# Finishing the last unit of an attention layer tile by tile, with the early tiles normalised on GpSimd

**Profile.** The page is one execution under the profiler, slowest core; times in us unless marked ns, Lnnn a source line. Parts: engine busy times, 40 slices in busy tenths (PEclk is TensorE's granted clock), DMA queues, the critical chain, the costliest instruction groups (busy, mean ns, idle before and its releaser), DMA issues.

```text
span 2235.1 us, 37281 instructions
## 1 busy us (share of the span) xinstructions
PE 2126.6 (95%) x14616; PEld 1970.0 (88%) x14616; DVE 1890.4 (85%) x2371; ACT 1010.3 (45%) x1413; POOL 643.0 (29%) x525
## 2 busy tenths in 40 slices
PE   6888968999999999999999999999999999999996
PEld 6888967888998999899989999899989998999886
DVE  7999976989878888898788878888788878887887
ACT  4676762434443444344444444444434443444334
POOL 0333337757311242124211421142213321332000
PEclk9999989999999999999999999999999999999998
DMA  3434326544422332233223333233223323332211
GB/s 122 164 104 141 122 74 233 193 161 152 141 94 95 104 120 93 90 104 123 95 95 99 115 104 100 91 118 109 90 95 118 109 91 99 113 105 90 83 60 38
DMA packets 90365, 248.51 MB, mean 111 GB/s; under 512 B 10208, under 2 KB 34400, under 8 KB 88032
## 3 DMA queue, kind: packets, MB, share of 16 engines
q1 hardware_dynamic: 67456, 176.45, 24.0%
q0 software_dynamic: 20288, 68.17, 9.3%
q10 hardware_dynamic: 2464, 1.71, 0.2%
HBM read 208.54 MB, written 37.75 MB: 110 GB/s over the span
## 4 chain that ended last, share of the span: by engine, by line
PE 74%; DVE 6%; issue 2%; ACT 1%; POOL 0%; DVEq 0%; ACTq 0%
PE l_acc L969 10%; PE l_acc L971 10%; PE l_acc L970 10%; PE l_score L909 9%; PE l_score L908 9%; PE l_score L907 9%; PE l_extra L907 5%; PE l_extra L909 5%; PE l_extra L908 5%; DVE l_pt_lo L1081 1%; DVE l_ring L1171 1%; DVE x L1197 1%; DVE l_ring L1148 1%; PE l_extra L920 1%; PE l_extra L924 1%
## 5 line engine op out<-in xcount | busy, mean ns | idle before, releaser
L969 PE MATMUL l_acc<-l_vp_hi,l_pt_hi 128*128 128x258 f32 x2048 | 587.8, 287 | 23.5 <-DVE x L1197 22.7
L853 POOL TENSOR_TENSOR l_w_lo<-w_raw,l_w_hi 128x512 fp32r<-128x512 f32 x182 | 301.5, 1656 | 1031.8 <-ACT l_w_hi L997 1030.3
L971 PE MATMUL l_acc<-l_vp_hi,l_pt_lo 128*128 128x258 f32 x2048 | 580.4, 283 | 0.0
L970 PE MATMUL l_acc<-l_vp_lo,l_pt_hi 128*128 128x256 f32 x2048 | 578.0, 282 | 0.0
L1017 ACT ACTIVATE l_ring<-l_ring 128x1024 f32<-128x1024 f32 x164 | 174.0, 1061 | 541.2 <-DVE l_ring L1171 541.1
L969 PEld LDWEIGHTS l_acc<-l_vp_hi,l_pt_hi 128*128 128x128 f32 x2048 | 390.1, 190 | 29.7 <-issue 26.7
L907 PE MATMUL l_score<-l_qt_hi,l_kt_hi 128*128 128x512 f32 x1024 | 404.6, 395 | 4.7 <-DVE l_ring L1148 2.6
L909 PE MATMUL l_score<-l_qt_hi,l_kt_lo 128*128 128x512 f32 x1024 | 403.8, 394 | 0.0
L908 PE MATMUL l_score<-l_qt_lo,l_kt_hi 128*128 128x512 f32 x1024 | 403.7, 394 | 0.0
L970 PEld LDWEIGHTS l_acc<-l_vp_lo,l_pt_hi 128*128 128x128 f32 x2048 | 392.1, 191 | 1.6
L971 PEld LDWEIGHTS l_acc<-l_vp_hi,l_pt_lo 128*128 128x128 f32 x2048 | 390.3, 191 | 0.0
(11 more groups left out here) (183 smaller groups left out, 4243.9 us busy)
## 6 DMA issues: line engine op xcount, KB each, us to landing
l_bias_t<-bias_scratch SPq DMA_DIRECT2D x224, 512.0 KB, 3.3
l_adj_n<-in_adj_dram SPq DMA_DIRECT2D x8, 2048.0 KB, 7.8
at_scratch<-l_raw SPq DMA_DIRECT2D x64, 256.0 KB, 2.1
l_bias_t<-at_scratch SPq DMA_DIRECT2D x32, 512.0 KB, 3.8
bias_scratch<-l_bias_t POOLq DMA_DIRECT2D x32, 512.0 KB, 3.6
w_raw<-in_L_gnn_Wv_dram POOLq DMA_DIRECT2D x64, 256.0 KB, 3.3
w_raw<-in_L_gnn_Wq_dram POOLq DMA_DIRECT2D x62, 256.0 KB, 3.3
w_raw<-in_L_gnn_Wk_dram POOLq DMA_DIRECT2D x56, 256.0 KB, 3.3
```

What stands on the lines that cost most here:

```text
L853: nc.gpsimd.tensor_tensor(lo, w_raw_tile(w), hi.bitcast(f32), ALU.subtract).then_inc(w_lo_pool, 1)
L969: nc.tensor.matmul(acc[:, t, 0:VW], pt_hi[p % 2][:, rc, rows], v_hi, start=first, stop=False)
L970: nc.tensor.matmul(acc[:, t, 0:D], pt_hi[p % 2][:, rc, rows], v_lo, start=False, stop=False)
L971: last = nc.tensor.matmul(acc[:, t, 0:VW], pt_lo[p % 2][:, rc, rows], v_hi, start=False, stop=end)
```

**Old kernel.**

| | before |
|---|---|
| median of 3 runs | 2236.8 us (2236.39 to 2237.32) |
| profiled execution, own time | 2236.93 us |
| its span in the trace | 2235.1 us |
| mean granted TensorE clock | 0.986 of full speed |
| TensorE busy | 2126.6 us (95%) |
| VectorE busy | 1890.4 us (85%) |
| ScalarE busy | 1010.3 us (45%) |
| GpSimd busy | 643.0 us (29%) |

**Reference program.**

```python
q = (x @ Wq).reshape(h, n, d); k = (x @ Wk).reshape(h, n, d); v = (x @ Wv).reshape(h, n, d)
a = jnp.einsum('hnd,hmd->hnm', q, k) * d ** (-0.5)
a = a + spatial_encoding + edge_encoding
mask = spatial_encoding == 0.0
a = jax.nn.softmax(jnp.where(mask, -1000000.0, a), axis=-1)
a = jnp.where(mask, 0.0, a)
out = jnp.einsum('hnm,hmd->hnd', a, v).transpose(1, 0, 2).reshape(n, h * d) @ Wout
x = _layernorm(x + out)        # (x - mean) / sqrt(var + 1e-5)
```

**Change tried.** The last unit's products run tile by tile, each tile telling VectorE that it is done, and VectorE finishes each tile with its statistics. GpSimd takes the reciprocal root of the early tiles with a power of -0.5 and normalises them. ScalarE takes one square root of a junk value once the early variances are there. The stores wait for GpSimd's counter for the early tiles, and for VectorE's for the late.

```diff
@@ -755,7 +755,7 @@
         tile_max, col_max = sb("tile_max", [P, TPB]), sb("col_max", [P, TPB])
         floor, capped, masked_exp, masked_sum, den, rden = (
             sb(n, [P, NT]) for n in ("floor", "capped", "masked_exp", "masked_sum", "den", "rden"))
-        ref_mask = sb("ref_mask", [P, 1])
+        ref_mask, neg_half, junk = sb("ref_mask", [P, 1]), sb("neg_half", [P, NT]), sb("junk", [P, 1])
         stats, mv, rstd = sb("stats", [P, NT, 6]), sb("mv", [P, NT, 2]), sb("rstd", [P, 3, NT])
 
         score = ps("score", [P, RC, BANK])
@@ -780,6 +780,7 @@
         mask = wo_raw[:].bitcast(bf16).rearrange("p k (h q) -> p (k h) q", q=BANK)
 
         dve_tick, pool_tick = sem("dve_tick"), sem("pool_tick")
+        tile_done, pool_norm, early_normed = sem("tile_done"), sem("pool_norm"), sem("early_normed")
         pre_in, w_in = [sem(f"pre_in{i}") for i in range(PRE)], [sem(f"w_in{i}") for i in range(2)]
         w_hi_done, w_lo_pool, w_lo_dve = sem("w_hi_done"), sem("w_lo_pool"), sem("w_lo_dve")
         x1t_stored, xh_in, xh_hi_done, xh_split = sem("x1t_stored"), sem("xh_in"), sem("xh_hi_done"), sem("xh_split")
@@ -837,7 +838,11 @@
                 load(p)
             out_v = g["out"].rearrange("(rc p c) d -> p c rc d", rc=RC, p=P)
             for c in range(C):
-                sp.wait_ge(normed, RC * (c + 1))
+                tiles = RC * (c + 1)
+                if tiles <= len(EARLY):
+                    sp.wait_ge(early_normed, tiles)
+                else:
+                    sp.wait_ge(normed, tiles - len(EARLY))
                 sp.dma_start(out_v[:, c], y[:, c * RC:(c + 1) * RC, :]).then_inc(out_done, 16)
             sp.wait_ge(out_done, 16 * C)
 
@@ -898,6 +903,16 @@
                     pool.wait_ge(bias_added, HS)
                     pool.sem_inc(pool_tick)
                     pool.dma_start(wo_raw[:], g["wout"][(h + 1) * D:(h + 2) * D, :].rearrange("(k p) n -> p k n", p=P)).then_inc(wo_in, 16)
+
+            nc.gpsimd.memset(neg_half[:], -0.5).then_inc(pool_norm, 1)
+            cols = slice(EARLY[0], EARLY[-1] + 1)
+            pool.wait_ge(pool_norm, 1)
+            pool.wait_ge(var_done, 1)
+            nc.gpsimd.tensor_tensor(rstd[:, 2, cols], rstd[:, 0, cols], neg_half[:, cols], ALU.pow).then_inc(pool_norm, 1)
+            pool.wait_ge(pool_norm, 2)
+            for t in EARLY:
+                nc.gpsimd.tensor_scalar(y[:, t, :], y[:, t, :], mv[:, t, 0:1], rstd[:, 2, t:t + 1], ALU.subtract,
+                                        ALU.mult).then_inc(early_normed, 1)
             pool.wait_ge(xh_in, 16 * (HEADS - 1))
             pool.wait_ge(wo_in, 16 * (HEADS - 1))
 
@@ -955,21 +970,30 @@
                         last = three(score[:, rc, :], kt_hi[:, k, keys], kt_lo[:, k, keys], q_hi[:, k, :], q_lo[:, k, :], k == 0, k == KT - 1)
                 last.then_inc(scored, 1)
 
+            def product(p, c, rc, t):
+                rows = slice(t * P, (t + 1) * P)
+                first, end = c == 0 and rc == 0, c == C - 1 and rc == RC - 1
+                v_hi, v_lo = vp_hi[:, c * RC + rc, :], vp_lo[:, c * RC + rc, :]
+                nc.tensor.matmul(acc[:, t, 0:VW], pt_hi[p % 2][:, rc, rows], v_hi, start=first, stop=False)
+                nc.tensor.matmul(acc[:, t, 0:D], pt_hi[p % 2][:, rc, rows], v_lo, start=False, stop=False)
+                return nc.tensor.matmul(acc[:, t, 0:VW], pt_lo[p % 2][:, rc, rows], v_hi, start=False, stop=end)
+
             def attend(p):
                 u, c = divmod(p, C)
                 pe.wait_ge(pt_split, p + 1)
                 pe.wait_ge(x_free, at["vp", u // NB, c] + 1)
                 if c == 0 and u > 0:
                     pe.wait_ge(acc_free, u)
-                for rc in range(RC):
-                    first, end = c == 0 and rc == 0, c == C - 1 and rc == RC - 1
-                    v_hi, v_lo = vp_hi[:, c * RC + rc, :], vp_lo[:, c * RC + rc, :]
+                if p < PAIRS - 1:
+                    for rc in range(RC):
+                        for t in range(TPB):
+                            last = product(p, c, rc, t)
+                    last.then_inc(attended, 1)
+                else:
                     for t in range(TPB):
-                        rows = slice(t * P, (t + 1) * P)
-                        nc.tensor.matmul(acc[:, t, 0:VW], pt_hi[p % 2][:, rc, rows], v_hi, start=first, stop=False)
-                        nc.tensor.matmul(acc[:, t, 0:D], pt_hi[p % 2][:, rc, rows], v_lo, start=False, stop=False)
-                        last = nc.tensor.matmul(acc[:, t, 0:VW], pt_lo[p % 2][:, rc, rows], v_hi, start=False, stop=end)
-                last.then_inc(attended, 1)
+                        for rc in range(RC):
+                            last = product(p, c, rc, t)
+                        last.then_inc(tile_done, 1)
 
             for item in FIRST:
                 extra_product(item)
@@ -1072,7 +1096,8 @@
                     cols = slice((u - 1) % NB * TPB, ((u - 1) % NB + 1) * TPB)
                     act.wait_ge(capped_done, u)
                     nc.scalar.activation(masked_exp[:, cols], capped[:, cols], ACT.Exp, bias=ref_mask[:, 0:1]).then_inc(masked_exp_done, 1)
-            standard(EARLY, 1)
+            act.wait_ge(var_done, 1)
+            nc.scalar.activation(junk[:], rstd[:, 0, 0:1], ACT.Sqrt)
             standard(LATE, 2)
 
         @block.vector
@@ -1199,6 +1224,25 @@
                 last.then_inc(acc_free, 1)
 
             norms = 0
+
+            def finish_last():
+
+                nonlocal norms
+                u = UNITS - 1
+                for t in range(TPB):
+                    n = u % NB * TPB + t
+                    cols = slice(n, n + 1)
+                    dve.wait_ge(tile_done, t + 1)
+                    dve.wait_ge(den_step, 3 * u + 1 + 2 * t)
+                    nc.vector.tensor_tensor(den[:, cols], acc[:, t, D:D + 1], masked_sum[:, cols], ALU.add).then_inc(den_step, 1)
+                    dve.wait_ge(den_step, 3 * u + 2 + 2 * t)
+                    nc.vector.reciprocal(rden[:, cols], den[:, cols]).then_inc(den_step, 1)
+                    dve.wait_ge(den_step, 3 * u + 3 + 2 * t)
+                    dve.wait_ge(acc_free, u + t)
+                    nc.vector.scalar_tensor_tensor(out=y[:, n, :], in0=acc[:, t, 0:D], scalar=rden[:, cols],
+                                                   in1=y[:, n, :], op0=ALU.mult, op1=ALU.add).then_inc(acc_free, 1)
+                    dve.wait_ge(acc_free, u + t + 1)
+                    row_stats([n])
 
             def row_stats(tiles):
                 nonlocal norms
@@ -1284,12 +1328,9 @@
                     row_stats(EARLY[2 * k:2 * k + 2])
                 if k == 6:
                     row_moments(EARLY)
-            normalize(EARLY, 1)
-            take_output(UNITS - 1)
-            dve.wait_ge(acc_free, UNITS)
-            row_stats(LATE)
+            finish_last()
             row_moments(LATE)
-            normalize(LATE, 2)
+            normalize(LATE, 1)
 
 
 # ---- launch: one core; inputs and outputs as the reference has them ----
```

**Outcome.**

| | before | after |
|---|---|---|
| median of 20 runs | 2236.6 us (2234.66 to 2239.91) | 2240.43 us (2237.96 to 2242.76) |
| profiled execution, own time | 2236.93 us | 2240.12 us |
| its span | 2235.1 us | 2238.3 us |
| GpSimd busy | 643.0 us | 663.7 us |
| start of the early tiles' variances to the end of the span | 21.3 us | 24.2 us |

What follows compares the result with a forecast made beforehand. The prediction took VectorE, last to end in the final fifteen microseconds, as the bound: 2236.8 us, less 1.6 us for its earlier finish, plus 0.8 us for overlaps with GpSimd, gave 2236.0 us, range 2234.2 to 2238.8.

Steps and rivals of the forecast that it cites:

- the early work leaves the path when it leaves VectorE: Last fifteen microseconds: the early tiles' normalising, 3.96 us, leaves VectorE, which ends last there.
- The sum: Whole kernel: 2236.8 - 1.6 + 0.8 = 2236.0 us.
- 1.6 us off for VectorE: Last unit: four tiles of 1.3 us from 2223.0 end at 2228.2, 1.6 us before 2229.8.
- 0.8 us for overlaps: VectorE's last splits, awaited by TensorE: two or three overlaps with GpSimd give back about 0.8 us.
- The long case: Kernel end: slow power, twelve GpSimd tiles of about 1.1 us stretch VectorE's operations, hold last stores: about 2241.5 us.
- The row at hand: Steady part: GpSimd's 512-wide operation, 2.15 us beside a VectorE subtraction; half of it priced a tile at about 1.1 us.
- The load of ScalarE's table for the square root: Kernel end: behind ScalarE's last cast before, claimed hidden in either kernel.

**Why the prediction was wrong.**

The forecast was 2236.0 us, no change that can be told, in a range up to 2238.8 us, and the kernel took 2240.4 us against 2236.6 us before. **The main cause is GpSimd's normalising of the twelve early tiles: 16.5 us behind a power of 3.15 us, so that it ends 20.1 us behind the early variances (the moment at which VectorE writes the variances of those tiles), where VectorE's last tile had been ready after 18.7 us before the change.** With GpSimd normalising only six of the twelve and the other six left out, the ratio went from 1.0018 to 0.9993 and the tail, the part of the span behind the early variances, from 24.2 us to 20.1 us (21.3 us before). With GpSimd's part alone, and the last unit finished in one piece as before, the loss was there in full: 1.0015, and 24.1 us.

**The step that failed** is that the early work leaves the path when it leaves VectorE. The sum took 1.6 us off for VectorE, added 0.8 us for overlaps, and held no term for GpSimd's own duration. The long case, about 1.1 us a tile and a slow power, was put down as the strongest way to the other side, at 2241.5 us, and "slower by over 0.2%" had a chance of 0.07. In the main that case is what happened: 1.21 us the shortest tile, 1.38 us the mean, 3.15 us the power, and the last stores held back. Only VectorE's small operations were not stretched while it finished the last unit: a tile's output took 0.48 us and its statistics 0.43 us with GpSimd at work and, in the run with the early tiles back on VectorE, without. That the ratio, 1.0018, still falls within the 0.2% that had a chance of 0.89 is luck, not support: the path was another. The row at hand was a two-input subtraction on twice the width, 1.28 to 2.15 us, and half of the longest was the price of a tile in the long case. Measured without VectorE, the two-input subtraction on 128x256 takes 0.61 us, but the subtract-and-multiply with column scalars 1.22 us. On VectorE the same tile costs 0.33 us (3.96 us for twelve), so the move made 4 us of work into 16.5 us.

**Not all of the 20.1 us is GpSimd's own price.** An estimate from the same operations run at the kernel's start: 0.33 us from the early variances to the power's start, 2.3 us for the power, 0.1 us to the first tile, and twelve tiles of 1.22 us come to about 17.4 us. The other 2.7 us are the power (3.15 us) and the first and third tile (2.29 and 2.07 us), which all ran beside VectorE's last subtractions; the other ten tiles took 1.22 us each on average. That is more than the 1.46 us by which GpSimd ended later than VectorE had. No run took this overlap away by itself, so what it cost the whole kernel is not shown.

**The loss in parts**, all behind the early variances: GpSimd ends 1.46 us later than VectorE did (20.12 against 18.66 us), and from there to the end of the span it takes 4.12 us in place of 2.68 us, 1.44 us more, as three stores are still to be issued in place of one. Together 2.9 us. With the two stores of the late tiles issued ahead of the store of the last two early ones, 1.1 us of it came back (a tail of 23.1 us, ratio 1.0012). The Trainium skill, GPSIMD Engine Reference, section Engine selection, puts a one-input operation of GpSimd at "roughly line-rate" and a two-input one at about half of VectorE's speed. This case's runs show the other order: the one-input tile takes 1.22 us alone, and the two-input one 0.61 us.

**The power was not a separate cost.** With a multiplication in its place GpSimd's first step was 2.1 us shorter, and its last tile ended at the same distance, 20.14 us against 20.12 us, since its first tile then stood 4.21 us beside three subtractions of VectorE and its third 2.25 us beside a fourth.

**VectorE's gain was right in kind, 1.3 us in place of 1.6 us.** The forecast had VectorE's statistics of the last unit end 1.6 us earlier, as it no longer normalises the early tiles and takes the last unit tile by tile. The first tile of that unit was there at 2223.3, or 2223.0 with the 0.3 us by which the early variances came later, as forecast, and a tile took 1.36 us against the 1.3 us forecast. The last statistics ended 1.30 us earlier. But with the early tiles moved to GpSimd and the last unit finished in one piece, 1.05 us of that was there already; the finish by tiles added 0.25 us, as four tiles of 1.36 us are longer than one pass of 3.6 us and only their start is earlier. Without the move, with the early tiles back on VectorE, the finish by tiles cost 2.0 us in the trace's tail; the ratio, 1.0008 (0.9999 to 1.0017), does not tell it from no change.

**The 0.8 us that the forecast gave back on the way to TensorE did not occur; a cost came elsewhere.** The forecast had VectorE's last subtractions, for which TensorE waits, stretched beside GpSimd, as one of 1.72 us in place of 1.21 us was in a steady stretch before. But VectorE's splits (the subtractions that make the low part) took 1.22 to 1.23 us beside GpSimd, as before, and TensorE's last product was at the same distance within 0.1 us. It was GpSimd that waited: its first tile took 2.29 us and its third 2.07 us. VectorE paid later, on the late tiles: 2.21 us for normalising in place of 1.38 us, and 0.39 us in place of 0.17 us for their variance; with GpSimd done in time, in the run with six tiles on it, both were back at 1.38 and 0.17 us. So the waiting can fall on either engine. The Trainium skill, SBUF — State Buffer, section Who interferes with whom, states that the two engines have one pair of SBUF ports in common, that a VectorE operation with two SBUF inputs or in a two-port mode contends with GpSimd for it, and that the loser is blocked and does not share. The trace agrees as to the blocking: the 4.21 us tile of the run with a multiplication stood beside three VectorE subtractions of 1.21 to 1.23 us, none of them longer than usual.

**The load of ScalarE's table for the square root** came behind its last cast in both kernels, and the forecast called it hidden in both. After the change it was: it was over at 2222.15, and the late tiles' root began at 2229.80. Before, it was not quite hidden. VectorE had ended its last subtraction at 2221.77 and waited 0.30 us for the root behind the load:

```profile
2220.53 1.28 ACT L1045 ACT_TABLE_LOAD   x1
...
2222.07 0.23 DVE L1228 RECIPROCAL l_rstd<-l_rstd 128x12 f32<-128x12 f32 x1 [0.30 <-ACT l_rstd L1045]
```

What stays open: the medians differ by 3.8 us, and the tail of the two traces accounts for 2.9 us. The interval of the ratio, 1.0011 to 1.0025, is 2.5 to 5.6 us and holds both; the rest was not traced.

**What to carry to other kernels.**

Work that leaves the engine that ends last has to be priced on the engine that takes it, with its start, its waits beside other engines and its queue to the end: twelve tiles of 0.33 us on VectorE were twelve of 1.2 to 2.3 us on GpSimd, and no row of a like operation was at hand to price them. Look at which transfers are queued behind the last piece of work; the order of the stores alone was worth 1.1 us here. And finishing piece by piece only pays where the engine would otherwise wait: here it gave 0.25 us with VectorE free and cost 2.0 us with VectorE late.

**What the runs showed of the hardware.**

- GpSimd's subtract-and-multiply on 128x256 takes 1.22 us with column scalars and 1.07 us with constants, with VectorE idle; its two-input subtraction 0.61 us. Its power takes 0.55 us on one column and 2.3 us on twelve at the kernel's start, and 3.15 us on twelve in the changed kernel's end, beside VectorE.
- With a multiplication in place of the power, GpSimd's first tile stood 4.21 us beside three VectorE subtractions in a row that kept their 1.21 to 1.23 us, though it began 0.9 us before the second of them.
- The same point of the program, with the same work in front of it, came at different times: the early variances started between 2212.07 and 2216.59 in the seven traces compared. A difference of 1 to 4 us at the end is better read from such a point than from the spans.
